# Eight transformer layers on one core: products in three fp32r passes become single f32 products

### What is the reference?

```
x += xattn_0(layernorm(x), ctx)   # 16 heads of 64, factors and mask on the scores
x += ffn_0(layernorm(x))          # gated; 512 shared columns, 16 experts of 64, 4 of them taken
x += xattn_1(layernorm(x), ctx)   # 16 heads of 64, no mask
x += ffn_1(layernorm(x))          # relu, 1024 inner columns
x += xattn_2(layernorm(x), ctx)   # additive tanh scores, gates
x += ffn_2(layernorm(x))          # gated; 8 experts of 256, weights by zone
x += xattn_3(layernorm(x), ctx)   # 16 heads of 16, mask
x += ffn_3(layernorm(x))          # relu, operands rounded to 8 bits
```

### What was edited?

Every call of `matmul_split` becomes one plain f32 matmul, and `matmul_split` goes. With it go the high and low copies of the weights, of the layer norm's transposes, of the probabilities, of the inner activations `h` and of `A` and `VO`, with their semaphores and waits. `h` has four whole buffers in the place of two with four halves. The expert weights are spread by one f32 product instead of two fp32r passes. In `a3_` the four reductions for the next layer (`extremes`), which stood between the subtractions of the fold, now follow one another.

```diff
-        def matmul_split(eng, out, w_hi, w_lo, v_hi, v_lo, start, stop):
-            eng.matmul(out, w_hi, v_hi, start=start, stop=False, skip_group_check=True)
-            eng.matmul(out, w_hi, v_lo, start=False, stop=False, skip_group_check=True)
-            return eng.matmul(out, w_lo, v_hi, start=False, stop=stop, skip_group_check=True)
...
-            A = R(n + "A", [P, KT, B, HK], F32R)
-            A_lo = R(n + "A_lo", [P, KT, B, HK], F32R)
...
+            A = R(n + "A", [P, KT, B, HK])
+            VO = R(n + "VO", [P, B, NR, D])
...
-                        if is_split(jobs[i - 2][0]):
-                            eng.wait_ge(fold_lo_taken, lo0 + sum(is_split(j[0]) for j in jobs[:i - 1]))
...
-            EXTREMES_AT = [len(jobs) - 9 + 2 * k for k in range(4)]
...
+            if early:
+                def dve_extremes(eng):
+                    for k in range(4):
+                        extremes(eng, k)
+                parts["vector"].append(dve_extremes)
...
-                            ins = matmul_split(eng, psum[:, o:o + w], lnT[i][:, kt, :], lnT_lo[i][:, kt, :],
-                                               A[:, kt, bass.ds(b, 1), h0 * S2:h1 * S2], A_lo[:, kt, bass.ds(b, 1), h0 * S2:h1 * S2],
-                                               kt == 0, kt == KT - 1)
+                            ins = eng.matmul(psum[:, o:o + w], lnT[i][:, kt, :], A[:, kt, bass.ds(b, 1), h0 * S2:h1 * S2],
+                                             start=kt == 0, stop=kt == KT - 1)
...
-                            if L.split_out:
-                                ins = matmul_split(eng, bank(5 + i, 0, D), pT[i][0:rows, r, :], pT_lo[i][0:rows, r, :],
-                                                   v, VO_lo[0:rows, bass.ds(b, 1), r, :], r == 0, r == NR - 1)
-                            else:
-                                ins = eng.matmul(bank(5 + i, 0, D), pT[i][0:rows, r, :], v, start=r == 0, stop=r == NR - 1)
+                            ins = eng.matmul(bank(5 + i, 0, D), pT[i][0:rows, r, :], v, start=r == 0, stop=r == NR - 1)
...
-                    eng.wait_ge(lo_done, nf * c + m + 1)
+                    eng.wait_ge(h_full, nf * c + m + 1)
...
-                        ins = matmul_split(eng, bank(5 + q // 2, D * (q % 2), D), h_hi[m % 4][:, cols], h_lo[m % 4][:, cols],
-                                           wd_hi[:, m, :], wd_lo[:, m, :], m == 0 and q % 2 == 0, m == nf - 1)
+                        ins = eng.matmul(bank(5 + q // 2, D * (q % 2), D), h[m % 4][:, cols], wd[:, m, :],
+                                         start=m == 0 and q % 2 == 0, stop=m == nf - 1, skip_group_check=True)
...
-                        if first(c) and m % WG == 0:
-                            eng.wait_ge(w_lo_done, m // WG + 1)
...
-                                ins = matmul_split(eng, bank(b0 + m % 2), hi[:, kt, P * m:P * m + P], lo[:, kt, P * m:P * m + P],
-                                                   lnT[:, kt, bass.ds(CN * c, CN)], lnT_lo[:, kt, bass.ds(CN * c, CN)], kt == 0, kt == KT - 1)
+                                ins = eng.matmul(bank(b0 + m % 2), w[:, kt, P * m:P * m + P], lnT[:, kt, bass.ds(CN * c, CN)],
+                                                 start=kt == 0, stop=kt == KT - 1)
...
-                            eng.matmul(bank((4, 7)[r % 2]), sel_r[:, r, :], cwT[:], start=True, stop=False)
-                            eng.matmul(bank((4, 7)[r % 2]), sel_r[:, r, :], cwT_lo[:], start=False, stop=True).then_inc(c_ready, 1)
+                            eng.matmul(bank((4, 7)[r % 2]), sel[:, r, :], cwT[:], start=True, stop=True).then_inc(c_ready, 1)
```

More of the change, by code:

```diff
@@ L45, with __init__ @@
 class Attention:
-    def __init__(self, name, dims, biased, fside, mask_value, split_out):
-        self.split_out = split_out
+    def __init__(self, name, dims, biased, fside, mask_value):
         self.name, self.dims, self.biased, self.fside, self.mask_value = name, dims, biased, fside, mask_value
@@ L280, in build @@
         fold_taken = sem("fold_taken")
-        fold_lo_taken = sem("fold_lo_taken")
         zeros_made = sem("zeros_made")
         prep = sem("fold_prepared")
-        folds = {"done": 0, "kv": 0, "ready": 0, "fold": 0, "lo": 0, "prep": 0}
+        folds = {"done": 0, "kv": 0, "ready": 0, "fold": 0, "prep": 0}
         attention_signals = {k: sem("tile_" + k) for k in (
@@ L291, in build @@
         "lnT_taken",
-        "lnT_lo_taken",
-        "pT_lo_taken",
         "sc_ready",
@@ L305, in build @@
         )}
-        attention_tiles = {"tiles": 0, "sc_steps": 0, "split": 0}
+        attention_tiles = {"tiles": 0, "sc_steps": 0}
         def attention(L):
@@ L356, in attention @@
                 bo_loaded = sem(n + "bo_loaded")
-                bo_at = last_VO[RLAST:RLAST + 1, :, :] if L.split_out else VO[RLAST:RLAST + 1, :, NR - 1, :]
+                bo_at = VO[RLAST:RLAST + 1, :, NR - 1, :]
                 parts["sync"].append(lambda eng: eng.dma_start(bo_at, d[n + "bo2"]).then_inc(bo_loaded, 16))
@@ L402, in attention @@
             folds["done"] += 1
-            kv0, ready0, fold0, lo0, prep0 = (folds[k] for k in ("kv", "ready", "fold", "lo", "prep"))
+            kv0, ready0, fold0, prep0 = (folds[k] for k in ("kv", "ready", "fold", "prep"))
             def pe_kv(eng):
@@ L454, in attention @@
             jobs += [("VO", b, r) for b in range(B) for r in range(0, NR, 2)]
-            def is_split(kind):
-                return kind == "A" or L.split_out
             def pe_fold(eng):
@@ L503, in act_fold @@
                             rows = P if r < NR - 1 else RLAST
-                            to = last_VO[0:rows, b, :] if L.split_out and r == NR - 1 else VO[0:rows, b, r, :]
-                            ins = eng.activation(to, psum[0:rows, (b0 + r - k) * BANK:(b0 + r - k) * BANK + D], ACT.Copy)
+                            ins = eng.activation(VO[0:rows, b, r, :], psum[0:rows, (b0 + r - k) * BANK:(b0 + r - k) * BANK + D], ACT.Copy)
                     ins.then_inc(fold_taken, 1)
-                if L.split_out:
-                    eng.wait_ge(fold_taken, fold0 + len(jobs))
-                    eng.activation(VO[0:lastrows, :, NR - 1, :], last_VO[0:lastrows, :, :], ACT.Copy).then_inc(fold_taken, 1)
@@ L536, in attention @@
-            parts["vector"].append(dve_fold)
-            folds["lo"] += sum(is_split(j[0]) for j in jobs)
+            if early:
[3 more added lines that the diff above has]
+                parts["vector"].append(dve_extremes)
             folds["kv"] += 2 * nm
             folds["ready"] += len(jobs)
-            folds["fold"] += len(jobs) + (1 if L.split_out else 0)
+            folds["fold"] += len(jobs)
             folds["prep"] += 3 if L.biased else 2
@@ L546, in attention @@
             lnx = [M(n + f"lnx{i}", [P, D]) for i in range(2)]
-            lnT = [M(n + f"lnT{i}", [P, KT, P], F32R) for i in range(2)]
-            lnT_lo = [M(n + f"lnT_lo{i}", [P, KT, P], F32R) for i in range(2)]
+            lnT = [M(n + f"lnT{i}", [P, KT, P]) for i in range(2)]
             sc = [(M2 or M)(n + f"sc{i}", [P, HK]) for i in range(2)]
             pr = [(M2 or M)(n + f"pr{i}", [P, HK + 1]) for i in range(2)]
[L551 to L555, removed]
+            pT = [(M2 or M)(n + f"pT{i}", [P, NR, P]) for i in range(2)]
             mx = M(n + "mx", [P, 2, H])
@@ L594, in turn_lnx @@
                         if has_before(T, 1):
-                            eng.wait_ge(s["lnT_lo_taken"], T0 + T)
+                            eng.wait_ge(s["lnT_taken"], T0 + T)
                         for kt in range(KT):
@@ L605, in scores @@
                         if g == 0:
-                            eng.wait_ge(s["lnT_lo_taken"], T0 + T + 1)
+                            eng.wait_ge(s["lnT_taken"], T0 + T + 1)
                         if has_before(T, 1):
@@ L623, in turn @@
                         if k >= 2 or has_before(T, 1):
-                            eng.wait_ge(pT_left, pT_base + 3 * T + k - 1)
+                            eng.wait_ge(s["pT_taken"], 3 * (T0 + T) + k - 1)
                         for r in PGROUPS[k]:
@@ L635, in product @@
                         b = T // TB
-                        eng.wait_ge(pT_left, pT_base + 3 * T + k + 1)
+                        eng.wait_ge(s["pT_taken"], 3 * (T0 + T) + k + 1)
                         if k == 0 and has_before(T, 2):
@@ L669, in body @@
                 def body(t, u):
[L670 to L686, removed]
                     def of_scores(g):
@@ L738, in body @@
                         eng.reciprocal(rs[:, i, :], sm[:, i, :]).then_inc(s["sum_steps"], 1)
-                    low(2)
                     of_scores(2)
@@ L858, in build, with normalise @@
         lnT_taken = sem("lnT_taken")
-        lnT_lo_taken = sem("lnT_lo_taken")
         EACH = NT + 1
-        calls = {"ln": 0, "lo": 0}
-        def normalise(n, lnx, lnT=None, lnT_lo=None, logits=None, dve_meanwhile=None, act_meanwhile=None):
```

(146 more changed lines are left out.)

25 lines of the change are left out of this document (removed).

### What does the profiler show before the change?

One profiled execution on the slowest core, in us unless ns is written; L12 is line 12 of the kernel. 1 busy time (PEld: TensorE's weight loads), 2 busy tenths in 40 slices (PEclk: granted clock), 3 DMA queues, 4 the chain that ended last, 5 costly groups with the idle time before them and its releaser, 6 DMA issues.

```text
span 1876.3 us, 24600 instructions
## 1 busy us (share of the span) xinstructions
PE 1606.7 (86%) x8395; PEld 1189.2 (63%) x8396; DVE 1048.0 (56%) x1993; ACT 792.0 (42%) x1169; POOL 537.5 (29%) x361
## 2 busy tenths in 40 slices
PE   6778869999977996998999999759999996788755
PEld 6667757888766885885333333248888884678623
DVE  4688865666666886332000110286545546799786
ACT  2222232222223443224999999633222222232274
POOL 1344453222214555341000000045222221355402
PEclk9899989999998998899999999979999998899966
DMA  6322020000001000003000000000000001000001
GB/s 220 136 68 67 27 90 1 1 0 0 0 1 48 1 0 20 1 0 139 1 0 1 0 1 0 0 23 1 1 1 0 0 0 49 1 1 0 1 1 45
DMA packets 33387, 44.39 MB, mean 24 GB/s; under 512 B 11787, under 2 KB 29325, under 8 KB 30758
## 3 DMA queue, kind: packets, MB, share of 16 engines
q1 hardware_dynamic: 33318, 43.48, 6.9%
HBM read 41.37 MB, written 2.10 MB: 23 GB/s over the span
## 4 chain that ended last, share of the span: by engine, by line
PE 43%; issue 24%; DVE 19%; POOL 8%; ACT 4%; DVEq 1%; DMA 1%; POOLq 1%; SPq 0%; ACTq 0%
PE psum L1568 17%; PE psum L272 6%; POOL f_h_lo L1201 6%; PE psum L273 5%; PE psum L274 5%; DVE f_lnx L896 2%; DVE a_sm L734 2%; DVE a_sc L715 2%; PE psum L486 1%; PE psum L478 1%; PE psum L628 1%; POOL a_sc L839 1%; PE psum L646 1%; ACT a_pr L813 1%; DVE a_pT_lo L682 1%
## 5 line engine op out<-in xcount | busy, mean ns | idle before, releaser
L1604 ACT ACTIVATE a_ring<-a_fT,a_txt 128x1024 f32<-128x1024 f32 x308 | 320.4, 1132 | 0.7 <-PE psum L1568 0.7
L1568 PE MATMUL psum<-a_ring,a_wide 128*32 128x512 f32 x1232 | 316.8, 598 | 1.9 <-ACT a_ring L1604 1.9
L1201 POOL TENSOR_TENSOR f_h_lo<-f_h,f_h_hi 128x512 fp32r<-128x512 f32 x144 | 188.1, 1306 | 452.7 <-ACT f_h_hi L1169 389.0
L1568 PEld LDWEIGHTS psum<-a_ring,a_wide 128*32 128x32 f32 x1232 | 108.1, 109 | 209.5 <-issue 192.3
L1180 ACT ACTIVATE f_th<-psum 128x512 f32<-128x512 f32 x112 | 66.9, 598 | 349.4 <-PE psum L274 349.4
L272 PE MATMUL psum<-f_wd_hi,f_h_hi 128*128 128x256 f32 x576 | 162.7, 283 | 8.4 <-DVE x L1221 5.4
L1254 DVE SCALAR_TENSOR_TENSOR f_h<-f_th,psum 128x512 f32<-128x512 f32 x112 | 77.0, 688 | 166.2 <-PE psum L274 164.4
L273 PE MATMUL psum<-f_wd_lo,f_h_hi 128*128 128x256 f32 x576 | 162.4, 282 | 0.0
L274 PE MATMUL psum<-f_wd_hi,f_h_lo 128*128 128x256 f32 x576 | 162.0, 281 | 0.0
L1616 DVE COPY a_rhoT<-psum 96x512 f32<-96x512 f32 x4 | 2.6, 682 | 282.5 <-PE psum L1568 282.5
L834 POOL TENSOR_TENSOR a_pr<-a_pr,a_rs 128x1232 f32<-128x1232 f32 x48 | 108.1, 2252 | 167.5 <-DVE a_rs L738 167.5
(11 more groups left out here) (265 smaller groups left out, 3572.5 us busy)
## 6 DMA issues: line engine op xcount, KB each, us to landing
a_fs<-in_fside SPq DMA_DIRECT2D x8, 1232.0 KB, 6.3
a_mk<-in_mask SPq DMA_DIRECT2D x4, 616.0 KB, 9.0
a_wk<-in_a_Wk SPq DMA_DIRECT2D x2, 1024.0 KB, 5.0
a_wv<-in_a_Wv SPq DMA_DIRECT2D x2, 1024.0 KB, 7.0
a_wqT<-in_a_WqT SPq DMA_DIRECT2D x2, 1024.0 KB
a_wo<-in_a_Wo SPq DMA_DIRECT2D x2, 1024.0 KB
x<-in_x SPq DMA_DIRECT2D x2, 1024.0 KB, 13.2
f_wg<-in_f_wg SPq DMA_DIRECT2D x1, 2048.0 KB
```

Source lines behind the costliest of these rows:

```text
L1201: eng.tensor_tensor(h_lo[m % 4][:], h[m % 2][:], h_hi[m % 4][:].bitcast(F32), ALU.subtract).then_inc(lo_done, 1)
L1568: ins = eng.matmul(bank(RHO_BANK[b] + half)[32 * q:32 * q + 32], wide[:, e, 31 - r:63 - r], ring[(n_ord * b + k) % RING][:, half * CN:(hal ...
L1604: eng.activation(ring[(n_ord * b + k) % RING][:], fT[b][:, e, :], ACT.Tanh, bias=txt[:, e, c:c + 1]).then_inc(tanh_done, 1)
```

### How fast was the old version?

| | |
|---|---|
| time, median of 3 runs | 1877.45 us |
| span of the profiled execution | 1876.3 us |
| TensorE (PE) busy | 1606.7 us, 86% |
| VectorE (DVE) busy | 1048.0 us, 56% |
| ScalarE (ACT) busy | 792.0 us, 42% |
| GpSimd (POOL) busy | 537.5 us, 29% |
| HBM traffic | 43.48 MB, 23 GB/s over the span |

### What happened to the run time?

New time over old: 1.0531, so slower.

The kernel takes 1976.22 us after the change (median of 4 runs, 1975.62 to 1977.16) against 1877.37 us before (median of 4 runs): 1.0531 times as long, 95% interval 1.0516 to 1.0546.

What follows compares the result with a forecast made beforehand. TensorE was taken to set the pace in the feed-forward layers. Dearer products cost 189 us, less 12, 25 and 5 us given back: net 147 us slower than 1877.37 us, so 2024 us, range 1990 to 2060 us.

Steps and rivals of the forecast that it cites:

- The price of one product: TensorE, changed products: plain f32 takes 0.87 us for 0.69 us at 128x512, 0.43 us for 0.355 us at 128x256.
- The blocks of the feed-forward layers: Feed-forward blocks: 161 us dearer, from 114 us in 112 gated, 21 us in 32 ungated, 26 us in 64 spreading products.
- The step by block: Each feed-forward block: 1.02 us more if gated, 0.66 us if ungated; a routed weight's spreading product rises from 2 x 0.23 to 0.87 us.
- The attention tiles: Tiles of three attention layers: 28 us dearer; scores 0.8 us a tile more, output product 0.75 us more in two layers.
- the second attention: Tiles of `a1_`: TensorE is busy 37 of 40 us, so they should lose about 18 us.
- the fourth attention: Tiles of `a3_`: VectorE is busy 37.5 of 40 us and loses its subtractions; 5 us of cost given.
- The first attention: Tiles of `a0_`: VectorE at 8 tenths by the slices, losing its subtractions; 5 us of cost given.
- The folds: Where attention weights are folded: subtractions and copies that TensorE waits for go, an estimated 12 us back.
- the openings: Three starts of feed-forward layers, TensorE about half idle: subtractions and copies it waits for go, an estimated 25 us back.
- The strongest way to the other side: Blocks and tiles: GpSimd and VectorE hand-overs, not TensorE, hold them; dropping them gives about 1850 us; chance of faster 0.02.
- 189 us of price: Feed-forward blocks and attention tiles: the summed cost of dearer products, before anything given back.
- savings: Dropped subtractions and copies that TensorE waits for: 12 us in folds, 25 us in openings, 5 us elsewhere, 42 us together.

### Why was the prediction right about the direction and wrong about the size?

The main cause of the measured outcome: TensorE sets the pace in most of the kernel, and one plain f32 product costs it more than three fp32r passes, 0.86 us for 0.69 us at 512 columns. (Here and below a half is a high or low part of an operand, of which three fp32r passes need both.) With the kernel before changed in its products alone, all halves still made and awaited, the time went from 1874.57 to 2038.03 us. Taking the halves away, with the same plain products, brings it to 1976.22 us, 61.8 us back. The sum, 163.5 less 61.8 us, is 101.7 us, the measured loss of 99 us but for the 2.8 us by which the kernel before differed between the two sets of runs.

Point by point:

- The price of one product was taken from two f32 products that the kernel already had (0.87 and 0.43 us against 0.69 and 0.355 us) and held: 0.86 and 0.43 us. The Trainium skill, "FP8 and Floating Point Precision", section "TensorE Precision Notes", says that a true FP32 product takes four passes through the array (high and low parts, each with each). By that rule, the trace agrees: in the last feed-forward layer a bf16 product of 512 columns is one record, and 25 of them (here between 1811.72 and 1817.28 us, at a granted clock of 1.00) start 0.216 us apart, 5.56 us less the tail of 0.38 us over 24 steps. Four of these make 0.86 us, the time of the plain f32 product.

```profile
1811.72 5.56 PE L1859 MATMUL psum<-f_qxT,f_q1T 128*128 128x512 bf16 x25
```

- The blocks of the feed-forward layers were to cost 161 us more and cost 135.8 us. With the halves kept they cost 145.9 us, and without them 10.1 us less. The step by block was near (a routed block rose by 1.37 us for 1.43 forecast, an unrouted gated one by 0.97 for 1.02, an ungated one by 0.64 for 0.66). Multiplying by all blocks was not, since a layer's ends and changes of chunk held waits into which part of the price fell. In the first such layer the first three blocks took 15.2 us before, 16.1 us with plain products and the halves kept, and 12.1 us after; the end from its last gate products took 11.5 us before and 10.2 us after, though all these hold dearer products; in the ungated layer the six blocks around its three changes of chunk took 26.0 us before and 25.4 us after.
- The attention tiles were to cost 28 us more and cost 5.2 us. Against its size this is the step that failed most. The prediction took TensorE as nearly full in the second attention at 37 of 40 us, and charged 18 us of the 25 us that its products cost more (1.55 us in each of 16 tiles); the stage rose by 7.8 us. TensorE had slack: its products alone need 9.77 us a tile after the change, so about 8.2 us before, and the tile took 9.4 us, which leaves an estimated 1.2 us in each of 16 tiles to swallow the price. Most of it was waiting for VectorE to make the low half of the probabilities: 11.1 us in 13 waits in this layer and 18.6 us in 13 in the fourth attention. With the output product alone made plain in these two layers, and that half gone, the kernel got 16.5 us faster. For the fourth attention 5 us were forecast and 0.5 us appeared: VectorE did hold its tile, at 37.5 busy us of 40, and it took 10.1 us with the hand-overs and takes 9.77 us now that TensorE's products alone set it. Both layers came to the same 9.77 us. The first attention was also given 5 us and became 3.1 us faster; with plain products and all halves kept its tiles took 197.8 us for 197.9, so TensorE's price shows nowhere in them.
- The folds were to give back 12 us and gave 19.1; the openings 25 us and gave 25.5. With the halves kept neither got shorter (157.1 for 156.7 us, 99.5 for 97.2 us), so these gains belong to the halves. The 25 us were an estimate from how idle TensorE is there, with no wait behind it, so the close match is in part luck. The reductions for the next layer's weights, now in one row in the fourth attention's fold, were not tested apart; with them there that fold shortened by 9.3 us.
- The strongest way to the other side was that hand-overs, not TensorE, hold the blocks and tiles. It holds in part, for the attention tiles and for the ends of the feed-forward stages, and not for the blocks in between. Without low halves but with three passes the kernel took 1794.71 us, so hand-overs were worth 80 us at the old products and 62 us at the new ones. That is less than the price of the products either way.

In sum 189 us of price were forecast in blocks and tiles, and 141.0 us appeared (135.8 and 5.2). Of savings 42 us were forecast, and folds and openings brought 44.6 us. The term that was mis-sized is what blocks and tiles cost, by 48 us, and the cause is that part of the price fell into waits of the very stages that it was charged to. Price and halves do not simply add: the plain product costs 163.5 us while the halves are there and 181.5 us when they are not. The miss can therefore be told the other way too. With the halves gone first, the same plain products cost 148.8 us in the blocks and 34.8 us in the tiles, against 161 and 28 us forecast, and what the forecast lacked is what dropping the halves alone, with three passes kept, took off inside the blocks and tiles: 13.0 and 29.6 us, where it gave back 5 us outside folds and openings. How the shortfall of the blocks divides among their ends and chunk changes is read from the traces; no run isolated it.

### What carries over to other kernels?

To price a dearer instruction on a nearly full engine, compare the period of the loop with the sum of the distances between the engine's own starts, not with its busy share: 37 busy us of 40 hid some 1.2 us of slack in a tile of 9.4 us. Here a stage that waited for another engine absorbed much of the price, and the blocks in between, that waited for none, paid nearly in full, so the two should be costed apart. In this kernel the splitting pays in the feed-forward blocks, where its hand-overs cost 10 us in 790 (and some 28 us in the openings), less than the 146 us of plain products, and costs time in the output product of attention, where TensorE had to wait for its low half.

### What did the runs show of the hardware?

- A pass in fp32r takes longer than a quarter of a plain f32 product. In the kernel before, at a granted clock of 1.00, passes of 512 columns start 0.23 us apart (2.77 us for twelve), and those of 256 columns 0.118 us; four passes in a plain product take 0.86 us, 0.215 us each, and 0.43 us at 256 columns, 0.108 us each. So three passes are not three quarters of the plain product but 0.69 of 0.86, 0.80, and the plain product costs 25% more, not a third.
- The product that spreads the expert weights, with 16 rows in place of 128, is not cheaper but takes 1.05 us up to the next (401.80 to 402.85 us), 0.19 us more than one with 128 rows; in the kernel before, its two fp32r passes took 0.66 us (426.91 to 427.57 us) where two others take 0.46 us. About 0.1 us more lies ahead of it, after the last down product, in both kernels. What causes it was not tested.
